# Linear layer and scores of a graph attention kernel in passes of 256 columns

### Which function is being tuned?

```python
# x: (32, 256, 384), adj: (32, 256, 256); W_left, W_right, W_lin: (2, 384, 384)
h = x
for l in range(2):
    m_left = einsum('bsh,oh->bso', h, W_left[l])
    m_right = einsum('bsh,oh->bso', h, W_right[l])
    u_left = einsum('bih,bjh->bij', h, m_left) / sqrt(384)
    u_right = einsum('bih,bjh->bij', h, m_right) / sqrt(384)
    u = u_left * adj_tri + u_left * diag_mask + u_right * swapaxes(adj_tri, 1, 2)
    delta_exp_u = exp(u) * adj
    attention = delta_exp_u / (sum(delta_exp_u, axis=2, keepdims=True) + 1e-10)
    h_lin = einsum('bsh,oh->bso', h, W_lin[l]) + b_lin[l]
    ctx = matmul(attention, h_lin)
    h = relu(layer_norm(ctx, ln_a[l], ln_b[l]))     # ddof = 1, eps 1e-3
out = layernorm(x + h)                              # eps 1e-5
```

### Which lines change?

`linear` makes its first 256 columns alone, and `scores(s, j)` makes the other 128 together with the first 128 of the scores of that row block, in passes that read two pieces of 128 columns (from `wt` and from `g`, which now lie in one tensor a row apart by 1280 columns). The last 256 columns of the scores follow in passes of their own. The projections' banks 0 and 1 and the two score banks are one PSUM tensor, so that the scores of a row block lie side by side across two banks. The first pass of `linear(s, 0)` of the first k and of equal parts has 6 further columns, the first of `project(s, 0)` has 2, which later passes overwrite or nobody reads. `wr_lo_last`, the separate tensor of the low parts of the third right block, is gone, and these parts lie with the others. `pt_hi` is made by ScalarE (`take_p`) and not by VectorE; VectorE and ScalarE have a new order inside a slot, and `project` waits for the masked scores of its bank. In the last slot the special order is gone (16 warm-up transposes in place of 6, and the context passes in the order in which their weights come). `out` is stored one slot later.

```diff
     HL = H + 2
     WARM_UP = 16
     WARM_MORE = 3
-    WARM_LAST = 6
+    WARM_LAST = 16
     TILE = 32
     QUARTERS = P // TILE
     LINE = 64
+    FURTHER = 2
+    FURTHER_LIN = 6
+    ROW = L * H + 2 * S
     DDOF = (H / (H - 1.0)) ** 0.5
 
     with ExitStack() as ctx:
...
                     view = view[(slice(None),) * (d + 2) + (slice(0, used) if used > 1 else 0,)]
                 return view
 
-            return {part: one(part, start) for part, start in zip(("hi", "lo"), starts)}
-
-        wr = placed("wr", (LINE // 4, 3 * LINE // 4), (L, NH * H), (NH, H), (NH, P), (P, 1))
-        wl = placed("wl", (LINE // 4, LINE // 4), (L, NH * H), (NH, H), (NH, P), (P, 1))
-        wt = placed("wt", (0, 0), (L, NH * H), (NH, H), (H, 1))
-        ht = placed("ht", (0, 0), (HALVES, NH * S), (NH, S), (S, 1))
-        g = placed("g", (LINE // 4, LINE // 4), (NH, 2 * S), (2 * S, 1))
-        hl = placed("hl", (0, 0), (NS, 7 * LINE), (HL, 1))
-        pt = placed("pt", (3 * LINE // 4, 3 * LINE // 4), (NS, S), (S, 1))
-        wr_lo_last = sb("wr_lo_last", [P, L * NH * P + LINE], F32R)[:, LINE // 4:LINE // 4 + L * NH * P].rearrange(
-            "p (l k r) -> p l k r", l=L, k=NH)
+            return {"hi": one("hi"), "lo": one("lo")}
+
+        wr = placed("wr", LINE // 4, (L, NH * H), (NH, H), (NH, P), (P, 1))
+        wl = placed("wl", LINE // 4, (L, NH * H), (NH, H), (NH, P), (P, 1))
+        ht = placed("ht", 0, (HALVES, NH * S), (NH, S), (S, 1))
+
+        wt_g = {part: sb(f"wt_g_{part}", [P, NH * ROW + S + LINE], F32R)[:, 3 * LINE // 4:3 * LINE // 4 + NH * ROW + S]
+                for part in ("hi", "lo")}
+        wt_g_rows = {part: flat[:, 0:NH * ROW].rearrange("p (k r) -> p k r", k=NH) for part, flat in wt_g.items()}
+        wt = {part: rows[:, :, 0:L * H].rearrange("p k (l h) -> p l k h", l=L) for part, rows in wt_g_rows.items()}
+        g = {part: rows[:, :, L * H:ROW] for part, rows in wt_g_rows.items()}
+        hl = placed("hl", 0, (NS, 7 * LINE), (HL, 1))
+        pt = placed("pt", 3 * LINE // 4, (NS, S), (S, 1))
         w_stage = sb("w_stage", [P, 3, NH, H])
         b_row = sb("b_row", [P, L, H])
         a_row = sb("a_row", [P, H])
         squares = sb("squares", [P, STREAMS, NS])
         unused = sb("unused", [P, H])
 
-        proj = [bank(f"proj{c}", [P, 2 * S]) for c in range(NH)]
-        score = [bank(f"score{j}", [P, 2 * S]) for j in range(NS)]
+
+        both = bank("both", [P, NS, 4 * S])
+        proj = [both[:, c, 0:2 * S] for c in range(NS)] + [bank("proj2", [P, 2 * S])]
+        score = [both[:, j, 2 * S:3 * S] for j in range(NS)]
+        score_row = [both[:, j, 3 * P:3 * P + SCORES] for j in range(NS)]
         ctx_ps = bank("ctx_ps", [P, NS, 2 * S])
         spare = bank("spare", [P, 2 * S])
-        first_bank = [score[0][:, 0:S], score[1][:, 0:S], ctx_ps[:, 0, 0:S]]
+        first_bank = [score[0], score[1], ctx_ps[:, 0, 0:S]]
         lin_bank = [[spare[:, 0:H], ctx_ps[:, 0, 0:H], ctx_ps[:, 1, 0:H]], [spare[:, 0:H]] * NH]
 
         block_loaded = [[sem(f"block{n}{c}_loaded") for c in range(NH)] for n in ("right", "left")]
...
                                                    w_stage[:, 2, o, k * P:(k + 1) * P], ident[:, :])
                     last.then_inc(wt_done, 1)
 
+            def turned(h, s):
+                return h[:, s.half].rearrange("p k s -> p (k s)")
+
             def project(s, c):
 
                 if c < NS:
                     pe.wait_ge(hl_full_ready, s.done(NS, c + 1 - NS))
+                    pe.wait_ge(masked_ready, s.done(NS, c + 1 - NS))
                 if c == 0 and not is_first(s):
                     pe.wait_ge(ht_hi_ready, s.done(NH, NH))
                     pe.wait_ge(ht_lo_ready, s.done(NH, NH))
-                for side in range(2):
+                for w, side in ((wr, 0), (wl, 1)):
                     if c == 0 and s.first_quad and s.phase == STREAMS:
                         pe.wait_ge(w_hi_ready, (2 + side + 1) * NH)
                         pe.wait_ge(w_lo_ready, (2 + side + 1) * NH)
                     if is_first(s):
                         pe.wait_ge(w_hi_ready, 2 * c + side + 1)
                     at = side * S
+
+
                     steps = [(k, a, b) for k in range(NH) for a, b in PASSES]
                     if is_first(s) and c == 0:
                         steps = [(k, a, b) for a, b in PASSES for k in range(NH)]
                             pe.wait_ge(ht_hi_ready if b == "hi" else ht_lo_ready, k + 1)
                         if is_first(s) and a == "lo":
                             pe.wait_ge(w_lo_ready, 2 * c + side + 1)
-                        last = nc.tensor.matmul(proj[c][:, at:at + S], w_columns(side, a, s.layer, c)[:, k],
-                                                ht[b][:, s.half, k, :],
+                        if step == 0 and side == 0 and not is_first(s):
+                            wide = S + FURTHER if c == 0 else S
+                        else:
+                            wide = S
+                        last = nc.tensor.matmul(proj[c][:, at:at + wide], w[a][:, s.layer, k, c, :],
+                                                turned(ht[b], s)[:, k * S:k * S + wide],
                                                 start=(step == 0), stop=(step == len(steps) - 1))
                 last.then_inc(g_done, 1)
 
             def linear(s, i):
+
+
                 pe.wait_ge(g_lo_ready, s.done(NH, i + 1))
                 if i == 0 and s.first_quad and s.stream == 0:
                     pe.wait_ge(wt_lo_ready, NH * (s.layer + 1))
                 for k in range(NH):
                     for a, b in PASSES:
-                        last = nc.tensor.matmul(proj[i][:, 0:H], ht[a][:, s.half, k, i * P:(i + 1) * P],
-                                                wt[b][:, s.layer, k, :],
+                        wide = S + FURTHER_LIN if i == 0 and k == 0 and a == b else S
+                        nc.tensor.matmul(proj[i][:, 0:wide], ht[a][:, s.half, k, i * P:(i + 1) * P],
+                                         wt[b][:, s.layer, k, 0:wide],
+                                         start=(k == 0 and a == b), stop=(k == NH - 1 and b == "lo"))
+
+            def third_columns(s, part, k, j):
+
+                at = k * ROW + s.layer * H + S
+                step = k * ROW + L * H + j * P - at
+                return wt_g[part][:, at:at + 2 * step].rearrange("p (n r) -> p n r", n=2)[:, :, 0:P]
+
+            def scores(s, j):
+
+                pe.wait_ge(g_lo_ready, s.done(NH, NH))
+                for k in range(NH):
+                    for a, b in PASSES:
+                        last = nc.tensor.matmul(proj[j][:, S:2 * S].rearrange("p (n r) -> p n r", n=2),
+                                                ht[a][:, s.half, k, j * P:(j + 1) * P], third_columns(s, b, k, j),
                                                 start=(k == 0 and a == b), stop=(k == NH - 1 and b == "lo"))
                 last.then_inc(hl_done, 1)
-
-            def scores(s, j):
-                if j == 0:
-                    pe.wait_ge(g_lo_ready, s.done(NH, NH))
-                pe.wait_ge(masked_ready, s.done(NS, j + 1 - NS))
                 for k in range(NH):
                     for a, b in PASSES:
-                        last = nc.tensor.matmul(score[j][:, 0:SCORES], ht[a][:, s.half, k, j * P:(j + 1) * P],
-                                                g[b][:, k, j * P:j * P + SCORES],
+                        last = nc.tensor.matmul(score[j], ht[a][:, s.half, k, j * P:(j + 1) * P],
+                                                g[b][:, k, (j + 1) * P:(j + 3) * P],
                                                 start=(k == 0 and a == b), stop=(k == NH - 1 and b == "lo"))
                 last.then_inc(score_done, 1)
 
                 linear(s, 0)
                 if s.first_quad and 1 <= s.phase <= NH:
                     transpose_lin(1, (s.phase - 1,))
-                if is_last(s):
-                    scores(s, 0)
-                    linear(s, 1)
-                else:
-                    linear(s, 1)
-                    scores(s, 0)
+                linear(s, 1)
+                scores(s, 0)
                 scores(s, 1)
 
             def first():
 
             def last():
 
-
-                context_bank_free(LAST)
-                pe.wait_ge(p_lo_ready, LAST.done(NS, 1))
-                for i in range(NS):
-                    for a, b in PASSES:
-                        context_pass(LAST, i, 0, a, b)
                 for _ in range(WARM_LAST):
                     nc.tensor.transpose(spare[:, 0:P], ident[:, :], ident[:, :])
-                pe.wait_ge(p_hi_ready, LAST.done(NS, NS))
-                for i in range(NS):
-                    context_pass(LAST, i, 1, "hi", "hi")
-                    context_pass(LAST, i, 1, "hi", "lo")
-                pe.wait_ge(p_lo_ready, LAST.done(NS, NS))
-                for i in range(NS):
```

(123 more changed lines are left out.)

### What did one profiled run look like?

One profiled execution on the slowest core, in us unless ns is written; L12 is line 12 of the kernel. 1 busy time (PEld: TensorE's weight loads), 2 busy tenths in 40 slices (PEclk: granted clock), 3 DMA queues, 4 the chain that ended last, 5 costly groups with the idle time before them and its releaser, 6 DMA issues.

```text
span 949.4 us, 18869 instructions
## 1 busy us (share of the span) xinstructions
PE 935.5 (99%) x6577; PEld 933.7 (98%) x6577; DVE 793.5 (84%) x1880; ACT 522.8 (55%) x1089; POOL 393.3 (41%) x423
## 2 busy tenths in 40 slices
PE   9999999999999999999999999999999999999994
PEld 9999999999999999999999999999999999999994
DVE  5887998779987799868998789977899778997787
ACT  4555654555546555465554565554655556555564
POOL 2223464235632355323563245522555315642252
PEclk9999999999999999999999999999999999999998
DMA  8753344233452335523444324533255232553101
GB/s 180 194 115 73 73 101 128 51 73 73 106 137 48 62 78 110 131 55 52 102 109 108 68 40 106 145 68 67 40 112 150 73 67 49 110 143 73 36 19 50
DMA packets 305454, 84.86 MB, mean 89 GB/s; under 512 B 268240, under 2 KB 305360, under 8 KB 305360
## 3 DMA queue, kind: packets, MB, share of 16 engines
q1 hardware_dynamic: 304016, 82.87, 38.6%
q10 hardware_dynamic: 1344, 0.79, 0.3%
HBM read 58.46 MB, written 25.17 MB: 88 GB/s over the span
## 4 chain that ended last, share of the span: by engine, by line
PE 98%; issue 1%; DVE 1%; POOL 0%; ACT 0%; POOLq 0%; DVEq 0%; ACTq 0%
PE proj L441 41%; PE score L463 21%; PE proj L452 21%; PE ctx_ps L483 14%; PE spare L516 0%; PE ctx_ps L490 0%; PE spare L415 0%; POOL out_inv L1014 0%; DVE stats L826 0%; POOL zy L1038 0%; POOL hl_lo L1019 0%; DVE zy L900 0%; PE score L520 0%; DVE zy L837 0%; POOLq L84 0%
## 5 line engine op out<-in xcount | busy, mean ns | idle before, releaser
L592 ACT CAST g_hi<-proj 128x512 fp32r<-128x512 f32 x192 | 112.7, 587 | 158.3 <-PE proj L441 158.3
L1019 POOL TENSOR_TENSOR hl_lo<-hl_full,hl_hi 128x384 fp32r<-128x384 f32 x127 | 152.1, 1210 | 100.0 <-ACT hl_hi L597 100.0
L441 PE MATMUL proj<-ht_hi,wr_hi 128*128 128x256 f32 x576 | 159.6, 278 | 0.0
L441 PE MATMUL proj<-ht_lo,wr_hi 128*128 128x256 f32 x576 | 159.1, 277 | 0.0
L441 PE MATMUL proj<-ht_lo,wl_hi 128*128 128x256 f32 x576 | 158.8, 276 | 0.0
L441 PE MATMUL proj<-ht_hi,wl_lo 128*128 128x256 f32 x576 | 158.7, 276 | 0.0
L441 PE MATMUL proj<-ht_hi,wl_hi 128*128 128x256 f32 x576 | 158.7, 276 | 0.0
L780 DVE TENSOR_TENSOR g_lo<-proj,g_hi 128x512 fp32r<-128x512 f32 x192 | 129.8, 676 | 17.7 <-ACT g_hi L592 14.7
L463 PE MATMUL score<-g_lo,ht_hi 128*128 128x384 f32 x384 | 129.3, 337 | 0.0
L463 PE MATMUL score<-g_hi,ht_hi 128*128 128x384 f32 x384 | 129.1, 336 | 0.0
L452 PE MATMUL proj<-wt_hi,ht_hi 128*128 128x384 f32 x384 | 128.8, 335 | 0.0
(11 more groups left out here) (114 smaller groups left out, 2408.3 us busy)
## 6 DMA issues: line engine op xcount, KB each, us to landing
x_res<-in_x SPq DMA_DIRECT2D x32, 384.0 KB, 3.8
z_rows<-zy SPq DMA_DIRECT2D x32, 384.0 KB, 2.4
tiles<-z_rows SPq DMA_DIRECT2D x128, 96.0 KB, 3.0
tiles<-in_x SPq DMA_DIRECT2D x124, 96.0 KB, 3.2
out<-zy SPq DMA_DIRECT2D x31, 384.0 KB, 2.7
adj_tiles<-in_adj SPq DMA_DIRECT2D x128, 64.0 KB, 2.6
adj_stage<-in_adj SPq DMA_DIRECT2D x32, 256.0 KB, 3.1
w_stage<-in_L_gnn_W_lin SPq DMA_DIRECT2D x2, 576.0 KB, 6.0
```

The source lines that it names most:

```text
L441: last = nc.tensor.matmul(proj[c][:, at:at + S], w_columns(side, a, s.layer, c)[:, k], ht[b][:, s.half, k, :], start=(step == 0), stop=(st ...
L592: nc.scalar.copy(g["hi"][:, c, :], proj[c][:, :]).then_inc(g_hi_ready, 1)
L1019: nc.gpsimd.tensor_tensor(hl["lo"][:, i, 0:H], hl_full[:, i, :], hl["hi"][:, i, 0:H].bitcast(F32), ALU.subtract).then_inc(hl_lo_ready, 1)
```

### How long did it take before?

| | before |
|---|---|
| median of 3 runs | 951.61 us (951.44 to 952.22) |
| the profiled execution | 951.15 us, its span 949.4 us |
| TensorE matmul busy | 935.5 us, 99% of the span, 6577 instructions |
| VectorE busy | 793.5 us, 84% |
| ScalarE busy | 522.8 us, 55% |
| GpSimd busy | 393.3 us, 41% |
| mean granted TensorE clock | 0.996 |
| chain of work that ended last, TensorE's share | 98% (L441 41%, L463 21%, L452 21%, L483 14%) |
| TensorE busy in the last 14.4 us, from 935.0 on | 3.05 us |

### Faster or slower?

The edit cost 1.7% of the run time.

The changed kernel took 967.92 us (967.24 to 968.79) against 951.86 us beside it, a ratio of 1.0169 with a 95% interval of 1.0156 to 1.0182: slower by 16 us, where 943.5 us had been forecast.

The account below looks back on a forecast made before the run. TensorE, busy for 99% of the span, was taken as the bound. 951.6 - 8.3 (narrower passes) - 1.0 (low block) + 0.2 (further columns) = 942.5 us; with 1 us for late slots, 943.5 us, between 941.3 and 948.5.

Parts of the forecast that it names:

- The cover holds, 1.5 us of 2.04 us are used: Last projection block: cover shrinks from 3.13 to 2.04 us, 1.5 us used; 1 us added over the run for late slots.
- 54 passes of 256 columns cost 6.12 us in place of 6.25 us: Linear layer and scores: 54 passes at 113.3 ns replace 36 wider ones, saving 0.13 us a slot, 8.3 us over 64.
- The last low block beside the others gives 0.015 us a slot: Last low block put back beside the others: up to 0.015 us a slot saved, about 1 us in all.
- The third columns in two pieces may cost 14 ns a pass: Rival: two distant pieces cost third columns 16 us over the run, ending near 959 us; slower by over 0.2% had 0.06.
- The ends: The end of the run, counted as unchanged within a microsecond.

### Why was the prediction wrong?

The 64 slots of the kernel go in rounds of eight, and a slot's place in its round, 0 to 7, is called its phase here. ScalarE takes each projection out as a high part and VectorE as a low part. The cover is the time for which TensorE can work on between the end of the third projection and the first pass that needs its low part: in the changed kernel the passes of `third_columns`.

**The main cause.** The change put the finishing of an output (`finish`, its last scaling and shift, 1.31 us of ScalarE) ahead of the rectifying of the next one (`rectify`) and of the second high part of g. With the finishing alone put behind the third high part the changed kernel took 948.56 us in place of 967.92 us; this one place costs 19.4 us, more than the whole loss of 16 us, and without it the change is a gain of 0.3% (ratio 0.9970, 0.9959 to 0.9981). It acts in the slots that both finish one output and rectify another, three phases of eight: 21 slots took 15.39 us and the others 14.38 us. In the one of phase 0 that was read, VectorE waited 0.48 us for the late second high part and 0.25 us for a power that GpSimd made behind its late residual, everything behind these waits moved, and TensorE waited for the third low part at the third columns. There are two routes: with the rectifying put ahead of the finishing, which frees GpSimd alone, the kernel took 962.05 us, and phase 7 kept its 15.3 us.

**The place does harm together with the rest of the change.** With the same move made in the old kernel it took 951.38 us, ratio 0.9999. This is when the third low part was there, in us after its projection ended, in one slot of each phase:

```
phase                                   7      0      1      4    cover
before                               2.14   2.53   2.38   1.51     3.13
changed                              2.57   2.68   2.88   1.51     2.06
changed, finishing put behind        1.55   1.84   1.84   1.51     2.06
before, finishing moved forward      2.20   2.55   2.75   1.51     3.13
```

So the finishing makes the low part 0.8 to 1.0 us later in the changed kernel and 0.03 to 0.4 us in the old one. Even 2.88 us would have fitted the old cover, and the 2.55 us of the old kernel would not have fitted the new one. What else differs is when the first high part begins, 2.24 us into such a slot in the old kernel and 3.47 us (482.03 - 478.56) in the changed one, because the masking of the second scores now stands behind output scalars that wait for GpSimd and because ScalarE makes two casts of 0.93 us together ahead of it. With the finishing put behind, it begins as late (3.55 us) and TensorE waits for almost nothing, so the late start and the short cover, even together, cost little without it. Which of the two reasons for the late start matters more was not tried, nor how the harm divides between the late start and the short cover.

**"The cover holds, 1.5 us of 2.04 us are used": the step that failed.** The sum took the lateness of the third low part from one slot of phase 4 and added 1 us over the run for the busier slots. In the trace before, the slots of phases 6, 7, 0 and 1 used 2.14, 2.14, 2.53 and 2.38 us of 3.13 us, each more than the new cover. The waits cost 21.1 us, not 1 us. All slots are alike in TensorE and not in the engines behind it, and the moved ScalarE and VectorE operations were not laid out in the fullest slot. VectorE's new order, which makes the low part ahead of the output's statistics, could have mended this, as 1.84 us with the finishing put behind shows; the place of the finishing undid it. The casts' move to ScalarE was judged by its share of 55%, a mean that says nothing of where in the slot they fall.

**To remove one wait was not enough.** With passes of 384 columns and everything else changed, the kernel took 971.45 us: the waits for the third low part went, and others for the masked scores came, at a projection that with these passes overwrites none of them. With the third low part made first on VectorE and the passes narrow, it took 964.95 us: again TensorE waited for the masked scores, which share a bank with that projection in the changed kernel and did not before. The lateness is VectorE's as a whole, and the change made a second deadline for it. The Trainium skill says of VectorE, in "DVE: scalar operands, raw-bit mode, write accounting and state across instructions", section "Flops that outlive an instruction", that its queue is one in-order queue. The trace agrees: in the slot of phase 0 that was read, the third low part's input was ready at 487.61 and it began at 488.83, behind a scalar that waited for GpSimd.

**"54 passes of 256 columns cost 6.12 us in place of 6.25 us": right in kind, 0.03 to 0.04 us too much.** In undisturbed slots the linear layer and the scores take 2.06 + 4.09 = 6.15 us, and the slot 14.38 us in place of 14.47 us; 0.09 us a slot and not 0.13. The first passes of the linear layer and of the third projection take about 0.12 us each, with or without the further columns.

**"The last low block beside the others gives 0.015 us a slot": it gives nothing.** The third projection takes 2.06 us in both kernels. In both its second pass takes 0.12 us, so this belongs to the start of the stage and not to the separate tensor.

**"The third columns in two pieces may cost 14 ns a pass": they cost nothing.** Nine of them take 1.02 us, 113 ns each. The 959 us that this rival named were nearer to the 967.92 us measured than the forecast was, but the time came from something else.

**The ends.** They were counted as unchanged within 1 us. The last slot took 0.66 us more, and the first projection of the second slot came 0.75 us later. The first slot finishes no output, and in the profiled runs of the changed kernel and its variants that projection began anywhere between 20.40 and 21.17, so no cause is given for its delay.

### What carries over to other kernels?

A pipeline of slots that repeat on the bottleneck engine need not repeat on the others: find the slot in which the helper engines have most to do, and lay the new order out there, engine by engine, before a cover is said to hold. Here four slots of eight already used more of the old cover (2.1 to 2.5 us) than the new one was long (2.06 us), and the slot that was read used 1.5 us.

The busy share of a helper doesn't settle it. VectorE was busy for 14.06 of the 14.47 us of the slot of phase 0 in the kernel before, with TensorE waiting for nothing, and for 13.68 of 15.34 us in the changed one, with a wait. What counts is when each hand-over is due. In a slot where the helper has little to spare (0.9 us of 14.38 us in phase 0, with the finishing put behind), an operation put ahead of a hand-over can cost most of its length (1.0 us a slot for 1.31 us of ScalarE here), and to hurry the one operation that is waited for may only move the wait. So look for the first place where the helper itself stands idle, and for what it waits for there.

### What did the runs show of the hardware?

A pass with fp32r operands starts 113.3 ns after the last at 256 columns and 173.6 ns at 384, at a granted clock of 1.00 (2.4 GHz), so 6.6 ns and 13.6 ns beyond 256 / 2.4 and 384 / 2.4. The widths differ in more than a fixed part.

The Trainium skill gives, in "TensorE: Matmul & The Clock Gate", section "Back-to-back issue gap", N / 2.4 + 2.5 ns as the gap of an isolated matmul at the full clock. By that, more and narrower passes would lose 18 x 2.5 = 45 ns a slot; this is an estimate from the page's figure for isolated matmuls. The passes here follow each other in a stream, and the measurement decides: the slot became 90 ns shorter.

A moving operand read as two pieces of 128 columns from places far apart took 113 ns, as one piece does.

After each of the 22 waits of TensorE at the third columns the first pass took about 0.22 us to the following start (489.56 to 489.78) and not 0.11. Behind 9 of the 22 the next 38 or so passes then took 117.7 ns each in place of 113.8 ns, at a granted clock that the profile still gives as 1.00, which adds 0.15 us; behind the others they did not. What decides between the two is not shown. So a wait costs 0.1 to 0.3 us beyond its length.
